# An eight-core fused block of two attentions, a feed-forward and a masked attention: probabilities transposed on TensorE instead of scores computed twice

## The edit

- Both attentions compute scores once, queries on the partitions, with the scale (negated) folded into q. VectorE takes the row minimum of the negated scores. In the cross attention ScalarE then takes the exponential straight from the bank, with the minimum as bias and the sum from its accumulator; in the self attention VectorE subtracts (`sa_sub`), ScalarE takes the exponential and VectorE sums (`sa_sum`).
- The probabilities are transposed on TensorE (`sa_PT`, `x_PT`: 16 + 48 transposes) and copied from PSUM by ScalarE or VectorE.
- The value matmuls write two heads to one group of 32 columns, zero-padded, so that the values stand transposed as the projection wants them. The reciprocals of the sums are spread over 16 columns, turned on TensorE (`sa_R`, `x_R`) and multiplied in; `nT` and `aT` are gone.
- L1 projects q (`q1`, 112 columns) from the residual, instead of `z`; `l1_b` is gone; the mask is added in PSUM by a bfloat16 matmul (`l1_fill`); exponential, transpose and output are done in pieces.
- `ffn_dn` and the projection of the cross attention share one PSUM accumulator, one addition (`x_r2`) ends it.
- PSUM: four banks for scores, one to ScalarE, two to VectorE, one for values.
- The order of the steps, the order of the loads and the output in two stores.

```diff
--- before.py
+++ after.py
...
-AR, VR = 3, 3
...
+SR, AR, VR = 4, 1, 2
...
 STEPS = [s.strip() for s in """
...
+    consts, warm 10, x_stats, sa_pre 0, hide, sa_pre 1, sa_pre 2, x_hat, x_T, sa_pre 3, qkv, qka, y_stats, warm 4,
+    sa_s 0 1 2 3, sa_min 0, ffn_up 5, y_bias, y_hat, sa_min 1, sa_sub 0, sa_min 2, ffn_up 0, sa_sub 1, ffn_up 7,
+    sa_min 3, sa_sub 2, ffn_up 4, sa_exp 0, sa_sub 3, v, sa_exp 1, ffn_up 3, sa_exp 2, sa_sum 0, sa_exp 3, sa_PT 0,
+    sa_PT 1, sa_PT 3, sa_sum 1, sa_PT 2, sa_sum 2, sa_sum 3, sa_rs, ffn_up 2, xs_T 1, xs_T 0, sa_mul, sa_pv 0,
+    sa_pv 1, sa_R, xb, k1 0, sa_proj, ln2_stats, k2 0, ln2_hat, k2 1, ln2_T, ffn_up 1, q2a, q2v, x_min 0 0,
+    x_min 0 1, v2 1, x_s 0 0, x_exp 0 0, x_min 0 2, x_s 0 1, x_s 0 2, x_exp 0 1, x_exp 0 2, x_s 0 3, x_min 0 3,
+    v2 0, k1 1, x_PT 0 0, x_exp 0 3, x_s 1 0, x_s 1 1, x_min 1 0, x_s 1 2, x_min 1 1, x_exp 1 0, x_exp 1 1,
+    x_PT 0 1, x_min 1 2, v2 2, x_s 1 3, x_min 1 3, x_exp 1 2, x_s 2 0, x_min 2 0, x_PT 0 2, x_PT 1 0, ffn_up 6,
+    x_rs 0, x_exp 1 3, x_PT 0 3, x_exp 2 0, x_exp 2 1, x_s 2 1, x_min 2 1, x_s 2 2, x_exp 2 2, x_s 2 3, x_exp 2 3,
+    x_PT 1 1, x_min 2 2, x_min 2 3, x_PT 1 3, x_exp 3 0, x_PT 1 2, x_pv 0, x_PT 2 0, x_s 3 0, x_s 3 1, x_s 3 2,
+    x_min 3 0, x_s 3 3, x_PT 2 3, x_min 3 1, x_exp 3 1, x_PT 2 1, x_PT 2 2, x_min 3 2, x_min 3 3, x_exp 3 2, x_pv 1,
+    x_pv 2, x_exp 3 3, x_R 0, x_PT 3 1, x_PT 3 0, ffn_dn 0, masks, x_PT 3 2, x_PT 3 3, ffn_dn 1, x_mul 0, x_R 1,
+    x_rs 1, x_mul 1, x_pv 3, x_r2, x_half, x_proj, v1 0, q1 0, q1 1, l1_fill, l1_exp 0, l1_min, l1_s, l1_exp 1,
+    l1_r2, l1_exp 2, v1 1, v1 2, l1_pT 1, l1_pT 0, l1_rs, l1_pT 2, l1_out""".split(",")]
+
+
+BY_DVE = {"ffn_up 0", "ffn_up 1", "ffn_up 2", "ffn_up 4", "ffn_up 6", "k1 0", "k1 1", "k2 1", "l1_pT 0", "l1_pT 1",
+          "q1 0", "q1 1", "sa_PT 0", "sa_PT 3", "v1 1", "v2 1", "v2 2", "x_PT 0 0", "x_PT 0 1", "x_PT 1 0", "x_PT 1 2",
+          "x_PT 1 3", "x_PT 2 0", "x_PT 2 1", "x_PT 2 2", "x_PT 3 1", "x_PT 3 2", "x_PT 3 3", "x_R 0", "xs_T 1"}
+
+
+EITHER = ("k1", "v1", "v2", "ffn_up", "k2", "xs_T", "sa_PT", "sa_R", "x_PT", "x_R", "q1", "l1_pT")
+TO_ACT = {n: 1 for n in ("x_T", "qka", "ln2_T", "q2a")}
+TO_DVE = {n: 1 for n in ("x_T", "ln2_T", "qkv", "v", "sa_proj", "q2v", "l1_r2")}
+TO_DVE["l1_out"] = CC
+
+X_TILE = NG
+PV_TILE = X_TILE + H
+R2_TILE = PV_TILE + 1
+L1_TILE = R2_TILE + 1
...
+        ringS = ctx.enter_context(nc.psum_tensor("ringS", [P, SR, 512], F32))
         ringA = ctx.enter_context(nc.psum_tensor("ringA", [P, AR, 512], F32))
         ringV = ctx.enter_context(nc.psum_tensor("ringV", [P, VR, 512], F32))
-        pvb = ctx.enter_context(nc.psum_tensor("pvb", [P, 2, 512], F32))
-
-
+        pvb = ctx.enter_context(nc.psum_tensor("pvb", [P, 512], F32))
...
+            load_weight("w1", w1, w1_d)
+            load_weight("wproj2", wproj2, wproj2_d)
             load_weight("wv", wv, wv_d)
-            load_weight("yT", yT, yT_d)
-            load_weight("wkT", wkT, wkT_d)
-            load_weight("wkv2", wkv2, wkv2_d)
+            load_weight("wq2", wq2, wq2_d)
             load_weight("wproj", wproj, wproj_d)
             load_weight("rows", brow, rows)
+            load("mask", mk_in[:, :], mask)
+            load_weight("wkT", wkT, wkT_d)
+            load_weight("yT", yT, yT_d)
+            load_weight("wvT", wvT, wvT_d)
+            load_weight("wkv2", wkv2, wkv2_d)
+            load_weight("w2", w2, w2_d)
             load_weight("wq1", wq1, wq1_d)
-            load_weight("wq2", wq2, wq2_d)
-            load_weight("w1", w1, w1_d)
-            load_weight("w2", w2, w2_d)
-            load_weight("wvT", wvT, wvT_d)
-            load_weight("wproj2", wproj2, wproj2_d)
-            load("mask", mk_in[:, :], mask)
-            sp.wait_ge(result_set, 1)
-            sp.dma_start(out, result[:, :]).then_inc(stored, 16)
-            sp.wait_ge(stored, 16)
+            for n in range(CC):
+                sp.wait_ge(result_set, n + 1)
+                sp.dma_start(out[:, P * n:P * n + P], result[:, P * n:P * n + P]).then_inc(stored, 16)
...
+                if kind == "sa_exp":
+                    act.wait_ge(s_emptied, g + 1)
+                    act.activation(sp_[:, g, :], sd[:, g, :, :].rearrange("t i s -> t (i s)"), ACT.Exp).then_inc(sexp_set, 1)
+                if kind == "sa_PT":
+                    act.copy(spT[:, g, :], tile(s)[0:T, 0:G * T]).then_inc(a_emptied, 1)
+                if kind == "sa_R":
+                    act.copy(R["sa"][:, :, :].rearrange("p c t -> p (c t)"), tile(s)[:, 0:CC * T]).then_inc(a_emptied, 1)
+                if kind == "x_exp":
+                    n = G * g + int(args[1])
+                    c, l = quad(g)
+                    act.wait_ge(xmin_set, n + 1)
+                    act.activation(xp[:, n, :], scores(X_TILE + n)[0:T, 0:J], ACT.Exp, bias=xmin[:, n:n + 1], scale=-1.0,
+                                   accum_out=per_head(total["x"])[:, c, int(args[1]), l:l + 1]).then_inc(s_emptied, 1)
+                if kind == "x_PT":
+                    act.copy(xpT[:, G * g + int(args[1]), :], tile(s)[0:JC, 0:NJ * T]).then_inc(a_emptied, 1)
...
+                    act.wait_ge(l1min_set, 1)
+                    act.activation(l1p[:, JC * g:JC * g + JC], scores(L1_TILE)[0:T, JC * g:JC * g + JC], ACT.Exp,
+                                   bias=l1min[:, :], scale=-1.0, accum_out=l1part[:, g:g + 1]).then_inc(l1p_set, 1)
                 if kind == "l1_pT":
...
+                    act.copy(p1T[:, g, :], tile(s)[0:JC, 0:T]).then_inc(a_emptied, 1)
...
+            def recip_of_sums(a, n, lo, hi):
+                dve.reciprocal(rs[a][:, lo:hi], total[a][:, lo:hi]).then_inc(rs_set[a], 1)
+                dve.wait_ge(rs_set[a], n)
+                dve.tensor_copy(rs_wide[a][:, lo:hi, :], rs[a][:, lo:hi].unsqueeze(2).to_broadcast([T, hi - lo, D]))\
+                   .then_inc(rs_wide_set[a], 1)
...
+                if kind == "sa_min":
+                    dve.wait_ge(s_filled, g + 1)
+                    dve.tensor_reduce(smin[:, g, :], scores(g)[0:T, 0:G * TW].rearrange("t (i s) -> t i s", i=G),
+                                      AX.X, ALU.min).then_inc(smin_set, 1)
+                if kind == "sa_sub":
+                    dve.wait_ge(smin_set, g + 1)
+                    dve.tensor_tensor(sd[:, g, :, :], smin[:, g, :].unsqueeze(2).to_broadcast([T, G, T]),
+                                      scores(g)[0:T, 0:G * TW].rearrange("t (i s) -> t i s", i=G)[:, :, 0:T],
+                                      ALU.subtract).then_inc(s_emptied, 1)
+                if kind == "sa_sum":
+                    dve.wait_ge(sexp_set, g + 1)
+                    dve.tensor_reduce(per_head(total["sa"])[:, :, g, :],
+                                      sp_[:, g, :].rearrange("t (c l s) -> t c l s", c=CC, l=2), AX.X, ALU.add)\
+                       .then_inc(stotal_set, 1)
+                if kind == "sa_rs":
+                    dve.wait_ge(stotal_set, NG)
+                    recip_of_sums("sa", 1, 0, H)
+                if kind == "sa_mul":
+                    dve.wait_ge(pv_filled, 1)
+                    dve.wait_ge(*emptied("sa_R"))
+                    dve.tensor_tensor(aT["sa"][:, :, :].rearrange("p c t -> p (c t)"), pvb[:, 0:CC * T],
+                                      R["sa"][:, :, :].rearrange("p c t -> p (c t)"), ALU.mult).then_inc(aT_set["sa"], 1)
...
+                if kind == "x_min":
+                    n = G * g + int(args[1])
+                    dve.wait_ge(s_filled, X_TILE + n + 1)
+                    dve.tensor_reduce(xmin[:, n:n + 1], scores(X_TILE + n)[0:T, 0:J], AX.X, ALU.min).then_inc(xmin_set, 1)
+                if kind == "x_rs":
+                    dve.wait_ge(s_emptied, X_TILE + HL * (g + 1))
+                    recip_of_sums("x", g + 1, HL * g, HL * g + HL)
+                if kind == "x_mul":
+                    dve.wait_ge(*emptied(f"x_R {g}"))
+                    if g == 0:
+                        dve.wait_ge(pv_filled, 2)
+                        dve.tensor_tensor(aT["x"][:, 0, :], pvb[:, 0:T], R["x"][:, 0, :], ALU.mult).then_inc(aT_set["x"], 1)
+                    else:
+                        dve.wait_ge(s_filled, PV_TILE + 1)
+                        dve.tensor_tensor(aT["x"][:, 1, :], scores(PV_TILE)[:, 0:T], R["x"][:, 1, :], ALU.mult)\
+                           .then_inc(s_emptied, 1)
+                if kind == "x_r2":
+                    dve.wait_ge(s_filled, R2_TILE + 1)
+                    dve.wait_ge(bsum_set, 1)
+                    dve.tensor_tensor(r2T[:, :, :], scores(R2_TILE)[:, 0:CC * T].rearrange("p (c t) -> p c t", c=CC),
+                                      bsum[:, :].unsqueeze(2).to_broadcast([P, CC, T]), ALU.add).then_inc(s_emptied, 1)
...
+                if kind == "l1_min":
+                    dve.wait_ge(s_filled, L1_TILE + 1)
+                    dve.tensor_reduce(l1min[:, :], scores(L1_TILE)[0:T, 0:J], AX.X, ALU.min).then_inc(l1min_set, 1)
```

(138 more changed lines are left out.)

470 lines of the change are left out of this document (114 added, 356 removed).

## The computation

```python
def L0(tgt, src):                      # scale = 256 ** -0.5
    x = layernorm(tgt, ln1)
    q, k, v = heads(split(x @ sa_wqkv, 3))
    wei = softmax(causal_and_padding(q @ k.T * scale))
    result = tgt + merge(wei @ v) @ sa_wproj + sa_bproj
    xq, xs = layernorm(result, ln2), layernorm(src, ln2)
    k2, v2 = heads(split(xs @ ed_wkv, 2)); q2 = heads(xq @ ed_wq)
    result += merge(softmax(q2 @ k2.T * scale) @ v2) @ ed_wproj + ed_bproj
    return result + relu(layernorm(tgt, ln3) @ ff_w1 + ff_b1) @ ff_w2 + ff_b2

def L1(x, y, mask):                    # one head, width 256
    q, k, v = x @ Wq.T + bq, y @ Wk.T + bk, y @ Wv.T + bv
    s = where(mask == 0, -1e9, q @ k.T)
    return softmax(s) @ v + x

out = L1(L0(x, ctx), ctx, mask)
```

## The kernel as it stood

| | |
|---|---|
| time before, median of 3 | 72.17 us (71.67 to 72.23) |
| profiled execution, its own time | 71.98 us |
| its span, slowest core (range over cores) | 70.2 us (68.7 to 70.2) |
| PE busy | 63.8 us (91%), 589 matmuls |
| PE weight loads busy | 49.0 us (70%) |
| DVE busy | 34.0 us (48%), 108 instructions |
| ACT busy | 26.8 us (38%), 69 instructions |
| POOL busy | 12.7 us (18%) |
| PE's share of the chain that ended last | 82% |
| granted TensorE clock, mean of the core | 0.973 (six of the cores 1.000) |

### One profiled run, no edit

How to read it: one execution, slowest core, us unless ns; L and a number is a source line. 1 busy time by engine, 2 the same in 40 slices (tenths; PEclk the granted TensorE clock), 3 DMA queues, 4 the chain that set the end, 5 groups by cost and what they waited for, 6 DMA issues and landing times.

```text
span 70.2 us, 1572 instructions; the slowest of 8 cores (68.7 to 70.2 us)
## 1 busy us (share of the span) xinstructions
PE 63.8 (91%) x589; PEld 49.0 (70%) x589; DVE 34.0 (48%) x108; ACT 26.8 (38%) x69; POOL 12.7 (18%) x30
## 2 busy tenths in 40 slices
PE   3996979899999999999998999999999999999640
PEld 1332957487876868895956899788889599578510
DVE  1964493838922316662819745649204222258020
ACT  0803143936656350245444434647383301003400
POOL 5427405005000000300039993000000000000000
PEclk9999999999999999999999999999995599999999
DMA  0799999999998200000000000000000000000002
GB/s 2 151 158 286 302 310 327 286 344 357 359 294 312 102 5 9 0 0 5 0 0 0 0 9 0 0 0 9 0 0 0 0 0 0 0 9 0 0 0 65
DMA packets 2537, 6.50 MB, mean 93 GB/s; under 512 B 418, under 2 KB 754, under 8 KB 2274
## 3 DMA queue, kind: packets, MB, share of 16 engines
q1 hardware_dynamic: 2384, 6.39, 30.0%
q10 hardware_dynamic: 146, 0.01, 0.2%
HBM read 6.28 MB, written 0.11 MB: 91 GB/s over the span
## 4 chain that ended last, share of the span: by engine, by line
PE 82%; DVE 9%; issue 2%; POOL 1%; ACT 1%; DVEq 0%
PE ringA L656 10%; PE ringA L759 9%; PE pvb L680 7%; PE pvb L791 7%; PE ringV L656 7%; PE ringV L829 6%; PE ringV L884 6%; PE ringA L867 5%; PE ringV L867 2%; PE ringA L732 2%; PE ringV L932 2%; PE ringV L797 2%; PE ringV L913 2%; PE ringA L768 2%; DVE mx_sa L560 2%
## 5 line engine op out<-in xcount | busy, mean ns | idle before, releaser
L570 DVE TENSOR_REDUCE mx_x<-ringV 112x1 f32<-112x375 f32 x16 | 8.0, 541 | 5.1 <-PE ringV L829 5.1
L759 PE MATMUL ringA<-q2m,k2T 32*125 32x112 f32 x96 | 9.7, 280 | 0.0
L759 PEld LDWEIGHTS ringA<-q2m,k2T 32*125 32x125 f32 x96 | 8.8, 183 | 0.1
L400 ACT ACTIVATE pT_x<-ringA 125x336 f32<-125x336 f32 x16 | 7.0, 451 | 4.4 <-PE ringA L768 4.4
L829 PE MATMUL ringV<-k2T,q2m 32*112 32x375 f32 x32 | 7.4, 515 | 0.0
L680 PE MATMUL pvb<-warm 128*128 128x512 bf16 x14 | 5.1, 542 | 1.2 <-DVE warm L464 1.2
L300 POOL TENSOR_TENSOR rstd<-veps,half 112x1 f32<-112x1 f32 (+1 forms) x3 | 2.0, 669 | 16.6 <-DVE veps L451 16.6
L768 PE MATMUL ringA<-nmx,minus 32*125 32x336 bf16 x16 | 4.8, 301 | 0.0
L680 PEld LDWEIGHTS pvb<-warm 128*128 128x128 bf16 x14 | 1.8, 132 | 4.0 <-issue 2.5
L884 PE MATMUL ringV<-hT,w_sb 128*128 128x112 f32 x32 | 4.0, 280 | 0.1
L884 PEld LDWEIGHTS ringV<-hT,w_sb 128*128 128x128 f32 x32 | 3.7, 191 | 0.6 <-DVE attn_x L586 0.4
(11 more groups left out here) (177 smaller groups left out, 122.4 us busy)
## 6 DMA issues: line engine op xcount, KB each, us to landing
w_sb<-w SPq DMA_DIRECT2D x2, 1024.0 KB, 14.1
wqk_sb<-wqk SPq DMA_DIRECT2D x1, 512.0 KB, 5.6
wkv_sb<-wkv SPq DMA_DIRECT2D x1, 512.0 KB, 10.0
wproj_sb<-wproj SPq DMA_DIRECT2D x2, 256.0 KB, 13.1
wq_sb<-wq SPq DMA_DIRECT2D x2, 256.0 KB, 10.4
y_in<-y SPq DMA_DIRECT2D x1, 384.0 KB, 6.7
yT_sb<-yT SPq DMA_DIRECT2D x1, 375.0 KB, 8.6
wv_sb<-wv SPq DMA_DIRECT2D x1, 256.0 KB, 7.1
```

The costliest lines, as they stand in the source:

```text
L400: act.activation(pT["x"][:, G * g + int(args[1]), :], tile(s)[0:JC, 0:NJ * T], ACT.Exp, scale=SCALE)\
L570: dve.tensor_reduce(mx["x"][:, g, i:i + 1], tile(s)[0:T, 0:J], AX.X, ALU.max).then_inc(v_emptied, 1)
L759: mm(t[0:JC, T * j:T * j + T], k2T[rows, c, JC * j:JC * j + JC], q2m[rows, c, l, :], start=(j == 0), stop=False)
```

## Expected

The prediction took TensorE to bound the kernel: 72.2 us, less 7.6 us of net TensorE work, plus 1 us for banks and 0.5 us for gaps, less 1.4 us in the tail, gives 64.7 us, range 61 to 68 us.

## On the chip

The changed kernel takes 64.05 us (64.03 to 64.65); the kernel before takes 72.19 us beside it. The profiled execution's span is 62.2 us on the slowest core (61.3 to 62.2), against 70.2.

A forecast was written before the change was run, and what follows sets the result against it.

The forecast's parts named there:

- the sum: Whole kernel, counted in TensorE's time: together 16 us removed and 8.4 us added, net about 7.6 us less.
- TensorE bounds the kernel: Whole kernel: TensorE is busy 91% of the span, and the chain that ended last lies 82% on it.
- the second scores were worth 6.3 us, their share of the chain: Cross attention: removing its second scores takes 9% of the 70.2 us span, or 6.3 us, off TensorE.
- the transposes would cost 0.107 us each: Both attentions: 64 added transposes of probabilities at 0.107 us each cost TensorE 6.8 us.
- the 0.88 us it was given: L1's q projection in the tail: costs TensorE about 0.9 us, since eight records of 112 columns took 1.06 us.
- TensorE's net loss would be 7.6 us: Whole kernel: 16 us of TensorE work removed, 8.4 us added, so TensorE loses about 7.6 us.
- VectorE and ScalarE would each have 16 us in the cross attention, under TensorE: Cross attention: 13 us each of minima, exponentials and copies, about 3 us each of other evictions; TensorE needs some 20 us.
- the few eviction banks would lose 1 us in the cross attention: Cross attention: one bank to ScalarE and two to VectorE leave TensorE little slack, perhaps 1 us lost.
- the self attention would lose 0.5 us in gaps: Self attention: VectorE's minima, subtractions and sums run in series; the feed-forward's first half fills that, leaving perhaps 0.5 us of gaps.
- the tail would gain 1.4 us beside the q projection's 0.9: Tail: exponential, transposes and stores in pieces shorten its waits by perhaps 1.4 us; the q projection was counted separately.

## Review

### Why the prediction was right: the sum held, several of its steps did not

The main cause of the 8.1 us is that TensorE, which sets the time, has less to do and still doesn't wait more. Between cores at full clock it is busy 55.0 us instead of 62.6 and idle 6.9 instead of 6.6 (medians), which makes 7.1 us. The remaining 1 us or so is a stretch at half clock that the slowest core had in its cross attention before and no core has there after. In the changed kernel added work costs its full time: with the cross attention's second scores put back as pure work its cross attention became 13.6 us longer on a core at full clock, and with L1's old way put back the kernel took 3.6 us more.

Less work alone, in the two trials of it, brought nothing. With the cross attention's second scores simply left out of the kernel before, it stayed at its time (ratio 1.003, interval 0.997 to 1.009), and L1's q projection alone brought it nothing. Banks matter as much: with the whole change in place but room for three score banks in the cross attention, it took 73.4 us, some 9 us more than with four, and was no faster than before the change (ratio 1.014, interval 1.006 to 1.022). That last run keeps the order that was made for four banks; an order made for three wasn't tried, so the 9 us belong to banks and order together.

What no run took alone: the self attention's part, the order of the loads and the turns of maxima and values. The stretch up to the second q projection has 3.3 to 3.9 us of the gain. Of that about 3 us is work of other branches that stood there before; the rest is not shown to belong to any one part.

**That TensorE bounds the kernel: right.** It was busy 26.58 of 27.21 us of the cross attention before, and 23.42 of 23.68 after. Putting the second scores back as pure work made that stage 13.6 us longer on a core at full clock. It bounds it only just: taking 32 of the 48 transposes out of the changed kernel brought the kernel 1.0 us and the stage 1.6 us, where 32 x 0.107 = 3.4 us were to go. TensorE's busy time fell by 2.5 us, and 0.9 us of that became idle time, since VectorE's minima (0.54 us) and copies (0.50 us) then released TensorE.

**That the second scores were worth 6.3 us, their share of the chain: wrong, this step failed.** Left out of the kernel before, they were 3.8 us of TensorE's time, because they ran beside the first scores (both sets together kept it busy for 11.5 us); 1.8 us of that turned into idle time and 1.6 us were lost to the half clock. A share of the chain says whose turn it was, not what its removal brings.

**That the transposes would cost 0.107 us each: somewhat low.** The 48 of the cross attention kept TensorE busy for 7.1 us and have 10% of the chain, 6.2 us or 0.13 us each, as three take 0.51 us right behind scores and 0.32 us elsewhere. The q projection took the 0.88 us it was given.

**That TensorE's net loss would be 7.6 us: right, in part by luck.** It was 7.6 us between the medians of cores at full clock (62.6 to 55.0), 6.5 us between the two cores compared by stage, 8.2 us between the slowest ones. But the second scores were put too high and the transposes somewhat low, and what made up for it stood in no term: four heads' scores now run together in 0.84 us, so that all scores of the cross attention keep TensorE busy for 4.5 us. That is 7.0 us less than both sets took before, and the transposes, 7.1 us, take it back. So exchanging second scores for transposes saved TensorE next to nothing by itself, where the sum had 6.3 us against 5.1.

**That VectorE and ScalarE would each have 16 us in the cross attention, under TensorE: right for VectorE.** It was busy 16.3 us, ScalarE 12.4 us, TensorE 23.4 us of 23.7.

**That the few eviction banks would lose 1 us in the cross attention: wrong in sign.** TensorE's idle time there fell from 0.63 to 0.26 us. What I had not seen is that the score banks carry the stage. With three of them the scores kept TensorE busy 7.7 us instead of 4.5 and it waited 2.9 us for exponentials. The Trainium skill says, in TensorEngine Tiling (Array Packing), Gotcha 1: PSUM Pressure, that "Different row tiles write to different PSUM banks". The trace agrees: with four banks four heads take 0.84 us, with three banks three take 0.87 us and the fourth alone 0.88 us.

**That the self attention would lose 0.5 us in gaps: somewhat low.** TensorE's idle time up to the second q projection rose by 0.7 us between the two cores compared (2.67 to 3.34), by 1.0 us between the medians.

**That the tail would gain 1.4 us beside the q projection's 0.9: too much.** It went from 10.12 to 10.32 us. The bias product's 0.63 us left it, the q projection's 0.88 us and the mask product's 0.16 us came in, so by the records the pieces gave back only some 0.2 us. With the q projection alone in the kernel before, the tail grew to 10.96 us, so by that run the rest of the change gave back some 0.6 us.

**What the L1 part brings is between two bounds.** Its old way in the changed kernel cost 3.6 us, part of that from where the run put it (0.9 us of new idle time). Its new way alone in the kernel before brought nothing (one undisturbed run, 72.6 us beside 71.8): on a core at full clock the cross attention became 0.8 us shorter and the tail 0.8 us longer. Here too the work was worth something only where nothing else held TensorE.

So the forecast of 64.7 us met 64.05 us with a right total, and that it came this close is luck: the parts were off by up to 2.5 us and cancelled, and the half clock, 1.1 us before the change, was in no term.

### What to carry to other kernels

A group's share of the chain, or its busy time, isn't the price of removing it: look for what runs beside it on other rows of the array, and for the wait that would end next. When heads are packed by groups of 32 rows, count the PSUM banks from score to exponential, because a bank too few costs the overlap and a wait; judge it by the order in which the batches are issued, not by the mean rate. Here less work brought time only together with the banks and the order that keep the engine fed, so test such halves apart before the gain is put down to one of them.

### What the hardware showed that was not expected

TensorE's clock fell to its lower level, 1.2 GHz of 2.4 (0.50 in the windows), after two different kinds of stretch. With the second scores left out of the kernel before, it fell on all eight cores to means of 0.92 to 0.97: there TensorE had idled 2.0 us of the 18.87 us ahead of the fall, and the last value matmuls took 2.40 instead of 1.29 us. With the second scores put back into the changed kernel, it fell in the second of two stretches of 10 us in which TensorE was busy 9.70 and 10.00 us, and stayed at 0.50 for over 20 us; such cores ended at 86 to 88 us in that run, beside others at 75 us. So neither idling nor steady work alone goes with the fall, and what sets it was not isolated. In the profiled run of the changed kernel no core's mean was under 0.994.
